# A five-part audio tower on eight cores: key and query projections of the first block as three float32r passes, fed by VectorE

## The edit

The key and query projections (`a.queries`, `a.keys`) become `mm3` calls, accumulated over the four hidden blocks. Their weights `k2` move from `W` to the split weights `WS`, with a load of their own, a high part made by ScalarE (`s.k2`) and a low part made by GpSimd in two halves. The four hidden blocks of the key and query branch are no longer read by ScalarE: VectorE computes max(x, -bias) into `K1H` (float32r), and once more, minus `K1H`, into `K1L`. Since max(x, -b) is relu(x + b) - b, eight one-column matmuls (`s.kb`) multiply `k2` by the bias once, and `BK`, their sum with the old second bias, takes that one's place. `K1` gives way to `K1H`, `K1L` and `G0`. The order lists of all four engines are new over their whole length (about 280 lines of the diff); only their beginnings are shown.

```diff
-WEIGHTS = [("conv", NPAIR * D), ("ident", D), ("k2", 4 * 2 * D), ("e2", 4 * D), ("attn", D),
+WEIGHTS = [("conv", NPAIR * D), ("ident", D), ("e2", 4 * D), ("attn", D),
            ("next", D), ("v", D), ("out", D), ("router", D), ("b2", D), ("w2", E1 * 2 * D)]
 
-SPLIT = [("k1", 512), ("e1", 512), ("qk", 8 * D), ("w1", E1 * H1)]
+SPLIT = [("k1", 512), ("e1", 512), ("k2", 8 * D), ("qk", 8 * D), ("w1", E1 * H1)]
 
...
     "gpsimd": """
-        a0.window a0.root a1.window a0.rstd1 a0.bias a1.root a1.rstd1 a1.bias s0.fc1 s0.qk/0 b0.presets
-        s0.qk/1 a0.rstd2 a1.rstd2 b0.rstd1 b0.bias b1.presets b1.rstd1 b0.qk0/k b0.qk1/k b0.qk2/k b0.qk3/k
...
+        a0.window a0.root b1.presets b0.presets a1.window a0.rstd1 a1.root s0.k2/0 s0.k2/1 a1.rstd1 a1.bias
+        s0.fc1 s0.qk/0 s0.qk/1 a0.bias a0.rstd2 a1.rstd2 b0.rstd1 b0.bias b0.qk0/k b1.rstd1 b0.qk1/k
...
     "tensor": """
-        a0.window a0.conv a0.conv/1 a0.conv/2 a1.window a1.conv a1.conv/1 a0.turn1 a1.conv/2 a0.hid0
+        a0.window a0.conv a0.conv/1 a0.conv/2 a1.window a1.conv a1.conv/1 a1.conv/2 a0.turn1 s0.kb a0.hid0
         a0.hid0/e a0.hid1 a0.hid1/e a0.hid2 a0.hid2/e a0.hid3 a0.hid3/e a0.queries a0.queries/1 a0.queries/2
-        a0.queries/3 a0.keys a1.turn1 a0.keys/1 a0.keys/2 a0.keys/3 a0.emb a1.hid0 a1.hid0/e a1.hid1
-        a1.hid1/e a1.hid2 a1.hid2/e a1.hid3 s0.ob a0.emb/1 a0.emb/2 a1.hid3/e a0.scores a1.queries
-        a1.queries/1 a1.queries/2 a1.queries/3 a1.keys a1.keys/1 a1.keys/2 a0.probsT a1.keys/3 a1.emb
+        a0.queries/3 a1.turn1 a0.keys a0.keys/1 a0.keys/2 a1.hid0 a1.hid0/e a0.keys/3 a0.emb a1.hid1
+        a0.emb/1 a1.hid1/e a1.hid2 a0.emb/2 a1.hid2/e a1.hid3 a1.hid3/e s0.ob a0.scores a1.queries
+        a1.queries/1 a1.queries/2 a1.queries/3 a1.keys a1.keys/1 a1.keys/2 a1.keys/3 a0.probsT a1.emb
         a0.attend a0.attend/1 a0.attend/2 a1.emb/1 a1.emb/2 a1.scores a0.turn2 a1.probsT a0.attn a1.attend
...
     "scalar": """
-        a0.tanh a0.turn1 s0.k1 s0.e1 s0.fc1 s0.qk a0.hid0 a0.hid0/e a0.hid1 a1.tanh a0.hid1/e a0.hid2
-        a0.hid2/e a0.hid3 a0.hid3/e a1.turn1 a1.hid0 a1.hid0/e a1.hid1 a1.hid1/e a0.queries a0.keys a1.hid2
-        a1.hid2/e a1.hid3 a0.emb s0.w1/0 s0.w1/1 a0.exp a1.hid3/e a0.probsT a0.probsT/2 a1.queries a1.keys
...
+        a0.tanh s0.k1 a0.turn1 s0.e1 a1.tanh s0.k2 a0.hid0/e a0.hid1/e a0.hid2/e a0.hid3/e a0.queries
+        a1.turn1 a1.hid0/e a1.hid1/e s0.fc1 a0.keys a0.emb s0.qk a1.hid2/e a1.hid3/e s0.w1/0 a0.exp s0.w1/1
+        a0.probsT a0.probsT/2 a1.queries a1.keys a1.emb a1.exp a0.turn2 a0.turn2/1 a1.probsT a1.probsT/2
...
     "vector": """
-        a0.squares a0.window a0.clamp a0.norm1 a0.scale1 s0.hid/0 a0.turn1 s0.hid/1 a1.window a1.clamp
-        a1.norm1 a1.scale1 a1.turn1 a0.queries a0.keys a0.scores a0.scores/1 a0.scores/2 a0.probsT a0.recip
-        a1.queries a0.attend a1.keys a0.moments2 a1.scores a1.scores/1 a1.scores/2 a0.scale2 s0.ob a0.scale3
...
+        a0.squares a0.window a0.clamp a0.norm1 a0.scale1 s0.hid/0 a1.window a1.clamp a0.turn1 s0.hid/1 s0.kb
+        a0.hid0 a0.hid1 a0.hid2 s0.kb/1 a1.norm1 a0.hid3 a1.scale1 a1.turn1 a1.hid0 a1.hid1 a1.hid2
+        a0.queries a0.keys a0.scores a0.scores/1 a1.hid3 a0.scores/2 a0.probsT a0.recip a1.queries a1.keys
+        a0.attend a0.moments2 a1.scores a1.scores/1 a1.scores/2 a0.scale2 a0.scale3 a1.probsT a1.recip
+        a0.attn a1.attend a1.moments2 a1.scale2 a1.scale3 a1.attn a0.last a0.result b0.norm1 b0.scale1 s0.ob
...
             l.hid_mm = sig("hid_mm", 8)
-            l.hid_out = sig("hid_out", 8)
+            l.hid_out = sig("hid_out", 4)
+            l.k1_out = sig("k1_out", 8)
...
-                l.K1 = l.G0 = buf_a("K1", [128, 4, NT])
-                l.EX = l.K1[0:TP, 0:CH, :]
+                with ExitStack() as only_hid:
+                    l.K1H = buf_a("K1H", [128, 4, NT], F32R, only_hid)
+                l.G0 = buf_a("G0", [128, 4, NT])
+                l.K1L = buf_a("K1L", [128, 4, NT], F32R)
+                l.EX = l.G0[0:TP, 0:CH, :]
...
             sp.dma_start(WS[:, 0:S_FIRST], split_w[:, 0:S_FIRST]).then_inc(hid_loaded.sem, 16)
+            sp.dma_start(WS[:, S_FIRST:S_QK], split_w[:, S_FIRST:S_QK]).then_inc(k2_loaded.sem, 16)
             sp.dma_start(W[:, W_FIRST:W_A], weights[:, W_FIRST:W_A]).then_inc(loaded.sem, 16)
             sp.dma_start(FW[:, :], ffw).then_inc(ffw_loaded.sem, 16)
-            sp.dma_start(WS[:, S_FIRST:], split_w[:, S_FIRST:]).then_inc(split_loaded.sem, 16)
+            sp.dma_start(WS[:, S_QK:], split_w[:, S_QK:]).then_inc(split_loaded.sem, 16)
...
             def pool_s(b):
+                for i in range(2):
+
+                    yield f"s.k2/{i}"
+                    r = slice(S_FIRST + i * 4 * D, S_FIRST + (i + 1) * 4 * D)
+                    lower(WL[:, r], WS[:, r], WH[:, r], 3)
+
                 yield "s.fc1"
-                lower(F1L[:, :], FW[:, 0:H0], F1H[:, :], 3)
+                lower(F1L[:, :], FW[:, 0:H0], F1H[:, :], 4)
                 for i in range(2):
 
                     yield f"s.qk/{i}"
-                    r = slice(S_FIRST + i * 4 * D, S_FIRST + (i + 1) * 4 * D)
-                    lower(WL[:, r], WS[:, r], WH[:, r], 4)
+                    r = slice(S_QK + i * 4 * D, S_QK + (i + 1) * 4 * D)
+                    lower(WL[:, r], WS[:, r], WH[:, r], 5)
...
-            def mm3(o, wt, xt):
-
-                pe.matmul(o, wt[0], xt[0], start=True, stop=False)
+            def mm3(o, wt, xt, first=True, last=True):
+
+                pe.matmul(o, wt[0], xt[0], start=first, stop=False)
                 pe.matmul(o, wt[0], xt[1], start=False, stop=False)
-                return pe.matmul(o, wt[1], xt[0], start=False, stop=True)
+                return pe.matmul(o, wt[1], xt[0], start=False, stop=last)
...
                     if j >= 2:
-                        pe.wait_ge(l.hid_out.sem, l.hid_out.at(n, 2 * j - 2))
+                        pe.wait_ge(l.hid_out.sem, l.hid_out.at(n, j - 1))
                     mm3(l.P[:, 2 * j % 3, 0:NT], ws("k1", j), (l.XHa[:, :], l.XLa[:, :])).then_inc(l.hid_mm.sem, 1)
                     yield f"a.hid{j}/e"
                     if j == 0:
                         pe.wait_ge(hi_split.sem, 2)
                         pe.wait_ge(lo_split_v.sem, 2)
                     if j >= 1:
-                        pe.wait_ge(l.hid_out.sem, l.hid_out.at(n, 2 * j - 1))
+                        pe.wait_ge(l.k1_out.sem, l.k1_out.at(n, 2 * j))
                     mm3(l.P[:, (2 * j + 1) % 3, 0:NT], ws("e1", j), (l.XHa[:, :], l.XLa[:, :])).then_inc(l.hid_mm.sem, 1)
 
                 for i, name in ((1, "a.queries"), (0, "a.keys")):
 
                     yield name
-                    pe.wait_ge(l.hid_out.sem, l.hid_out.at(n, 7))
+                    if i == 1:
+                        pe.wait_ge(hi_split.sem, 3)
+                        pe.wait_ge(lo_split_g.sem, 2)
+                        pe.wait_ge(l.hid_out.sem, l.hid_out.at(n, 3))
+                    else:
+                        pe.wait_ge(l.k1_out.sem, l.k1_out.through(n))
                     for j in range(4):
                         if j > 0:
                             yield f"{name}/{j}"
-                        mm = pe.matmul(l.P[:, 2 * i, 0:NT], w("k2", 2 * j + i), l.K1[:, j, :],
-                                       start=(j == 0), stop=(j == 3))
+                        pe.wait_ge(l.k1_out.sem, l.k1_out.at(n, 2 * j + 2))
+                        mm = mm3(l.P[:, 2 * i, 0:NT], ws("k2", 2 * j + i), (l.K1H[:, j, :], l.K1L[:, j, :]), j == 0, j == 3)
                     mm.then_inc(l.embkq_mm.sem, 1)
 
                 yield "a.emb"
...
+                yield "s.kb"
+                pe.wait_ge(k2_loaded.sem, 16)
+                pe.wait_ge(small_loaded.sem, 48)
+                for i in range(2):
+                    for j in range(4):
+                        at = S_FIRST + (2 * j + i) * D
+                        mm = pe.matmul(PC[:, 0, i:i + 1], WS[:, at:at + D], col("bk1", j), start=(j == 0), stop=(j == 3))
+                mm.then_inc(side_mm.sem, 1)
...
                 for j in range(4):
 
-                    yield f"a.hid{j}"
-                    s.wait_ge(l.hid_mm.sem, l.hid_mm.at(n, 2 * j + 1))
+                    yield f"a.hid{j}/e"
+                    s.wait_ge(l.hid_mm.sem, l.hid_mm.at(n, 2 * j + 2))
                     if b == 0 and j == 0:
                         s.wait_ge(small_loaded.sem, 48)
-                    s.activation(l.K1[:, j, :], l.P[:, 2 * j % 3, 0:NT], ACT.Relu,
-                                 bias=col("bk1", j)).then_inc(l.hid_out.sem, 1)
-                    yield f"a.hid{j}/e"
-                    s.wait_ge(l.hid_mm.sem, l.hid_mm.at(n, 2 * j + 2))
                     if j == 0:
                         s.wait_ge(l.tok_mm.sem, l.tok_mm.at(n, 1))
                     s.activation(l.E1t[:, j, :], l.P[:, (2 * j + 1) % 3, 0:NT], ACT.Relu,
...
                 for nth, (i, name) in enumerate(((1, "a.queries"), (0, "a.keys"))):
 
```

(116 more changed lines are left out.)

138 lines of the change are left out of this document (52 added, 86 removed).

## The computation

```python
h = _L0_tok_ref(x, L0_tok_kernel, L0_tok_bias)       # 9-tap convolution, norm, tanh: [32, 367, 128]
h = h + _L0_attn_ref(_layernorm(h), ...)             # the change acts here
h = h + _L0_ffn_ref(_layernorm(h), ...)              # 128 -> 512 -> 128 feed-forward
h = h + _L1_attn_ref(_layernorm(h), ...)             # 8 heads
h = h + _L1_ffn_ref(_layernorm(h), ...)              # 8 experts, top 2

def _L0_attn_ref(x, We1, be1, We2, be2, Wk1, bk1, Wk2, bk2):
    embs = relu(x @ We1.T + be1) @ We2.T + be2       # 128 -> 512 -> 128
    kq = relu(x @ Wk1.T + bk1) @ Wk2.T + bk2         # 128 -> 512 -> 256
    K, Q = kq[..., :128], kq[..., 128:]
    A = softmax(Q @ K.T)
    return A @ embs
```

## Where the time went without the edit

| | us |
|---|---|
| time, median of 3 runs | 340.79 (340.65 to 356.79) |
| the profiled execution's own time | 340.45 |
| its span, slowest core (core 2) | 338.6 |
| spans of the eight cores | 336.4 to 338.6 |
| TensorE (PE) busy | 303.2 (90%) |
| VectorE (DVE) busy | 201.0 (59%) |
| ScalarE (ACT) busy | 180.4 (53%) |
| GpSimd (POOL) busy | 70.3 (21%) |
| mean granted TensorE clock, by core | 0.984 to 0.994 |

### One profiled run, no edit

One profiled execution on the slowest core, in us unless ns is written; L12 is line 12 of the kernel. 1 busy time (PEld: TensorE's weight loads), 2 busy tenths in 40 slices (PEclk: granted clock), 3 DMA queues, 4 the chain that ended last, 5 costly groups with the idle time before them and its releaser, 6 DMA issues.

```text
span 338.6 us, 5274 instructions; the slowest of 8 cores (336.4 to 338.6 us)
## 1 busy us (share of the span) xinstructions
PE 303.2 (90%) x1930; PEld 247.1 (73%) x1930; DVE 201.0 (59%) x623; ACT 180.4 (53%) x370; POOL 70.3 (21%) x120
## 2 busy tenths in 40 slices
PE   1959997977988999899999999999999999999993
...
DVE  2254137556999754574235864798999535565433
ACT  0235572635627666581656446768427787464450
...
PEclk9979999899999999999999999999999999999998
...
DMA packets 3473, 7.43 MB, mean 22 GB/s; under 512 B 444, under 2 KB 2552, under 8 KB 3192
## 3 DMA queue, kind: packets, MB, share of 16 engines
...
...
## 4 chain that ended last, share of the span: by engine, by line
PE 62%; DVE 21%; ACT 11%; issue 3%; POOL 1%; DMA 1%; SPq 0%; DVEq 0%; ACTq 0%
PE PC L1027 7%; DVE MX L1412 7%; PE P L765 6%; ACT ET L1181 5%; PE P L914 4%; PE P L696 4%; PE P L932 4%; PE P L725 4%; PE P L698 4%; PE P L697 4%; PE P L1027 3%; PE P L775 3%; PE P L803 2%; PE PC L696 2%; PE P L895 2%
## 5 line engine op out<-in xcount | busy, mean ns | idle before, releaser
L1412 DVE TENSOR_REDUCE MX<-P 124x1 f32<-124x367 f32 x96 | 44.8, 530 | 5.7 <-PE P L895 5.3
L1181 ACT ACTIVATE ET<-P 124x372 f32<-124x372 f32 (+1 forms) x96 | 40.2, 493 | 5.9 <-PE P L932 4.6
L1212 ACT ACTIVATE G<-PC,C 128x372 f32<-128x372 f32 x48 | 27.1, 571 | 28.8 <-PE PC L698 28.6
L1027 PE MATMUL PC<-W,G 128*124 128x128 f32 x288 | 38.6, 273 | 0.7 <-ACT G L1212 0.7
L1027 PEld LDWEIGHTS PC<-W,G 128*124 128x124 f32 x288 | 36.6, 186 | 1.6 <-ACT G L1212 1.3
L932 PE MATMUL P<-Q,KZ 128*124 128x372 f32 (+1 forms) x96 | 32.1, 389 | 3.0 <-ACT ET L1181 1.6
L895 PE MATMUL P<-KZ,Q 128*124 128x372 f32 x96 | 31.9, 377 | 1.1 <-DVE MX L1412 0.7
L603 POOL TENSOR_TENSOR smA<-smA,EXPO 124x3 f32<-124x3 f32 (+1 forms) x12 | 12.2, 1014 | 90.2 <-DVE smA L1320 58.3
L932 PEld LDWEIGHTS P<-Q,KZ 128*124 128x124 f32 (+1 forms) x96 | 16.4, 183 | 15.5 <-ACT ET L1181 8.0
L1502 DVE SCALAR_TENSOR_TENSOR HC<-PC,CB,HC 124x128 f32<-124x128 f32 x72 | 20.8, 344 | 11.0 <-PE PC L1027 10.6
L1155 ACT ACTIVATE QKL<-P,C 128x372 fp32r<-128x372 f32 x32 | 19.7, 662 | 13.5 <-PE P L698 13.5
...
## 6 DMA issues: line engine op xcount, KB each, us to landing
...
```

What stands on the lines that cost most here:

```text
L1027: mm = pe.matmul(tm((e + 1) % 2, k.PC)[:, c, :], chunk(k.G1[:, (2 * e + j) % 4, :], c), w("w2", 2 * e + j), start=(j == 0), stop=(j == 1))
L1181: s.activation(l.ET[0:rows, h % ET_HEADS, k, :], l.P[0:rows, st_bank(i), 0:NT], ACT.Exp, scale=FACTOR).then_inc(l.exp1.sem, 1)
L1212: s.activation(k.G1[:, t % 4, :], k.PC[:, bank, 0:NT], ACT.Gelu, bias=col("b1", t))\
L1412: v.tensor_reduce(l.MX[:, u // CH, u % CH:u % CH + 1], l.P[0:TP, (1 + u) % 3, 0:L], AX.X, ALU.max)\
```

## Forecast, written ahead of the run

The prediction took TensorE to bound the kernel where the change acts. Its sum was 340.8 - 4.3 + 1.5 = 338.0 us, less 0.8 us for the new orders: 337.2 us, range 333.6 to 341.0.

## On the chip

The edit saved 0.6% of the run time.

The changed kernel takes 339.22 us (median of 19 runs, 337.57 at the lowest) against 341.12 us before (19 runs): ratio 0.994, 95% interval 0.9921 to 0.996, about 2.0 us less. Now and then an execution is much slower, with several cores at a low clock (up to 377.78 us before, 367.37 after); ratios, mean spans and half-clock times leave these out. The prediction was 337.2 us with a range of 333.6 to 341.0.

A forecast was written before the change was run, and what follows sets the result against it.

The forecast's parts named there:

- Three float32r passes cost 0.51 us where the float32 matmul cost 0.645, 4.3 us over 32 of them.: Key and query projections on TensorE: 0.135 us spared for each of 8 x 4 matmuls, 4.3 us off the time.
- TensorE is full where the change acts, so that what it is spared comes off the end.: TensorE at 30 to 45 and 160 to 190 us: busy 14.84 of 15.00 and 29.68 of 30.00 us, so savings mostly count.
- Bias matmuls 0.5 us, waits for VectorE's reads 1 us.: Added work: eight one-column matmuls in the first stage, charged 0.5 us; TensorE waiting in the first pair, charged 1 us.
- The new orders win back 0.8 us.: Order lists laid to the new work: should recover 0.8 us of TensorE's 35 us of idle time.
- The strongest way to the other side: Both pairs: VectorE becomes slower partner, delaying score and max stage; 2 x 4 us come back, 344 us; no separate chance given.

## Review

### Why the prediction was right, and which step failed

The kernel went from 341.12 to 339.22 us, ratio 0.994, where 337.2 us was forecast. The main cause of the gain is the shorter projections: with these put back as float32 matmuls, and all else as changed, the kernel took 343.79 us (ratio 1.0071), so the passes are worth 1.3%, 4.5 us. Against them stand the new orders and what they did to TensorE's clock: on the old instructions the new orders alone took 343.63 us (ratio 1.0075), 2.6 us more. 2.6 - 4.5 = -1.9 us, nearly all of the measured 2.0, which leaves the moved reads and the bias matmuls at about nothing.

These are prices in the reported time, and they contain what each edit did to the clock. On cores where the clock fell at the same places the passes are worth less: from the first hidden matmul to the end 310.6 us with them and 314.0 without, 3.4 us (one core each, with 3.4 us at half clock behind that matmul and 3.4 us near 280 us in both). So about 1 us of the 4.5 goes with the clock.

- *Three float32r passes cost 0.51 us where the float32 matmul cost 0.645, 4.3 us over 32 of them.* The price of one is right in the trace (0.51 us from one hidden block to the next). That the time shows 4.5 us, so near to 4.3, is in part luck: at like clock it is 3.4. The Trainium skill, page "FP8 and Floating Point Precision", section "TensorE Precision Notes", says that true FP32 takes four passes through the array; three passes for four would give, as an estimate, 0.75 of the time, and the trace has 0.51/0.645 = 0.79.
- *TensorE is full where the change acts, so that what it is spared comes off the end.* Nearly true of the second pair: with float32 there the third sequence's attend step (the first attention's weights times the embeddings) comes 1.86 us later, of 16 x 0.135 = 2.16 possible. In the first pair only 1.18 us of 2.16 arrive at that step on cores of like clock; TensorE, 14.8 us busy of 15 between 30 and 45 us before, is busy 13.9 us there after. With float32 in the first pair alone the kernel still took 2.6 us more (342.67 us, ratio 1.0015), and the rest goes with the clock: six of eight cores then ran about 7 us at half clock between 80 and 130 us, with the three passes none.
- *Bias matmuls 0.5 us, waits for VectorE's reads 1 us.* The reads took the forecast 0.60 us each, and TensorE waited 1.1 us for one of them in the core looked at. The bias matmuls took 3.4 us where the clock was low and left TensorE no idle time there ahead of the hidden blocks. But the sum of both charges is not seen in the time: the kernel with float32 projections and VectorE's reads (1.0071) is as fast as that with ScalarE's (1.0075), both in the new orders, and of two cores with like clock the one with VectorE's reads was 1.4 us ahead at the third sequence's attend step. Without the bias matmuls (337.82 us, ratio 0.9914) the mean span moved by 0.1 us.
- *The new orders win back 0.8 us.* This step failed, in its sign. The new orders alone cost 2.6 us. On cores near a clock of 0.99 they are even (336.8 against 336.6 us); what they cost is time at half clock, 14.4 us a core against 9.5. The sum had no term for the clock at all. The changed kernel carries it as well, 13.9 us: cores near a clock of 0.985 went from 337.6 to 334.0 us, but more of the cores are now below that level, and the time follows the slowest of eight. That these 3.6 us are just the sum that was forecast is luck: at like clock the passes gave 3.4 us and not 4.3, the added work cost nothing that shows and not 1.5, and the orders gave nothing and not 0.8, and these errors cancel.
- *The strongest way to the other side: VectorE becomes the slower partner, 344 us.* It did not happen with the new orders. With the same instructions in lists close to those of before, TensorE waited 6.7 us for VectorE's low parts (1.1 us in the changed kernel) and the kernel took 351.6 us. So some such placement of VectorE's reads is a condition for the gain, and not 0.8 us on top of it; whether the old lists with another placement would do as well, no run shows.

What sets the clock's dips is not settled. Putting the bias matmuls into TensorE's gap ahead of its first turn of normalised rows took the half-clock time between 18 and 35 us from 6.0 to 1.7 us a core, and it came back between 80 and 130 us, 4.3 us where there had been none, at the same total time (339.36 us). Why the later stretch dips when the kernel arrives there at another moment, with busy shares alike, no run here shows.
